# One load of constants, and inputs normalised in three groups of tiles, in a fused attention and mixture-of-experts kernel

**Profiler page.** The page is one execution under the profiler, slowest core; times in us unless marked ns, Lnnn a source line. Parts: engine busy times, 40 slices in busy tenths (PEclk is TensorE's granted clock), DMA queues, the critical chain, the costliest instruction groups (busy, mean ns, idle before and its releaser), DMA issues.

```text
span 446.0 us, 11236 instructions
## 1 busy us (share of the span) xinstructions
PE 387.2 (87%) x3614; PEld 271.4 (61%) x3614; DVE 355.2 (80%) x804; ACT 288.8 (65%) x606; POOL 271.3 (61%) x372
## 2 busy tenths in 40 slices
PE   0677899999999999999999999999985958988870
PEld 0444666767677667676767676776773844544450
DVE  5967989999999999999998999998978552433336
ACT  3598787778777777877777777878942134454310
POOL 2069766875886786778787687664657320334530
PEclk9999999999999999999999999999996796999896
DMA  8950939999920000000000000000872122334117
GB/s 214 256 215 2 146 49 321 271 313 279 272 70 0 0 0 0 0 0 0 0 0 0 0 0 0 1 1 3 327 312 94 47 83 62 111 97 122 49 30 259
DMA packets 33661, 44.65 MB, mean 100 GB/s; under 512 B 2906, under 2 KB 31071, under 8 KB 32736
## 3 DMA queue, kind: packets, MB, share of 16 engines
q1 hardware_dynamic: 24928, 33.76, 24.8%
q0 software_dynamic: 6608, 9.45, 9.7%
q10 hardware_dynamic: 2096, 1.07, 1.0%
HBM read 27.29 MB, written 23.27 MB: 113 GB/s over the span
## 4 chain that ended last, share of the span: by engine, by line
PE 68%; DVE 9%; issue 5%; DMA 5%; POOL 4%; ACT 4%; SPq 2%; another core or an unknown queue 1%; ACTq 1%; POOLq 0%; DVEq 0%
PE proj_ps L1006 18%; PE proj_ps L998 8%; PE pv_ps L1058 7%; PE score_ps L1035 7%; PE out_ps L1068 6%; PE headT_ps L1024 5%; PE probT_ps L1044 3%; PE score_ps L1024 3%; PE proj_ps L1224 2%; PE headT_ps L1224 2%; DMA cenf<-in_cen 2%; DMA wp_sb<-ybuf 1%; DVE arena L1389 1%; PE proj_ps L1172 1%
## 5 line engine op out<-in xcount | busy, mean ns | idle before, releaser
L1006 PE MATMUL proj_ps<-arena 128*128 128x512 f16 x384 | 100.0, 383 | 3.0 <-DVE arena L1419 3.0
L1427 DVE BATCH_NORM_STATS2 st<-rot 128x6 f32<-128x256 f32 x192 | 72.5, 418 | 10.5 <-ACT rot L724 9.9
L586 POOL TENSOR_TENSOR rot<-rot,cw 128x512 f32<-128x512 f32 x64 | 78.0, 1240 | 2.5
L724 ACT ACTIVATE rot<-proj_ps 128x512 f32<-128x512 f32 x96 | 56.1, 584 | 7.5 <-PE proj_ps L1006 5.9
L656 POOL DMA_INDIRECT ybuf<-arena,bslot x24 | 23.8, 991 | 47.3 <-DVE bslot L1686 21.8
L1006 PEld LDWEIGHTS proj_ps<-arena 128*128 (+1 forms) x384 | 32.5, 98 | 32.3 <-issue 3.8
L745 ACT ACTIVATE rot<-rot,cw 128x128 f32<-128x128 f32 x128 | 40.9, 391 | 11.3 <-POOL cw L580 10.7
L998 PE MATMUL proj_ps<-arena 128*128 128x512 f16 x192 | 46.7, 379 | 0.6 <-POOL arena L542 0.6
L592 POOL TENSOR_TENSOR reg<-reg,rinv 128x512 f32<-128x512 f32 x32 | 33.5, 1046 | 20.5 <-DVE rinv L1437 20.5
L1058 PEld LDWEIGHTS pv_ps<-reg,vv 64*128 64x128 f32 x512 | 31.1, 187 | 13.5 <-issue 9.5
L1068 PE MATMUL out_ps<-wp_sb,reg 128*128 128x256 bf16 x256 | 34.9, 282 | 4.4 <-DVE reg L1472 2.1
(11 more groups left out here) (254 smaller groups left out, 879.3 us busy)
## 6 DMA issues: line engine op xcount, KB each, us to landing
zbuf<-fill SPq DMA_DIRECT2D x1, 16576.5 KB, 62.3
arena<-in_wffn SPq DMA_DIRECT2D x4, 1536.0 KB, 13.4
arena<-zbuf SPq DMA_DIRECT2D x36, 64.2 KB
wkv_stage<-in_wkvN SPq DMA_DIRECT2D x1, 2048.0 KB, 15.3
wp_sb<-in_wpT POOLq DMA_DIRECT2D x1, 2048.0 KB, 16.2
wp_sb<-ybuf SPq DMA_DIRECT2D x8, 256.0 KB, 4.7
xs<-in_x SPq DMA_DIRECT2D x2, 512.0 KB, 5.3
vv<-in_wqN POOLq DMA_DIRECT2D x1, 1024.0 KB, 12.4
```

The lines of the kernel that those rows point to most:

```text
L586: gp.tensor_tensor(r, r, cw[:, 4 * i:4 * i + 4].unsqueeze(2).to_broadcast([P, 4, D]), ALU.mult)\
L724: act.activation(raw[c % 2][i], proj_ps[i % 2][:, :], ACT.Copy).then_inc(proj_evac, 1)
L1006: mm = pe.matmul(ps, lhs, w[kind][:, ch, 512 * b:512 * b + 512], start=(k == 0), stop=(k == 3))
L1427: ins = ve.bn_stats(st[:, 4 * i + h:4 * i + h + 2, :].rearrange("p h s -> p (h s)"), raw[c % 2][i][:, h * D:(h + 2) * D].rearrange("p (h d ...
```

**Timings so far.**

| what | value |
| --- | --- |
| median of the runs | 446.1 us |
| time of the profiled execution | 447.85 us |
| its span | 446.0 us |
| busy: TensorE, VectorE, ScalarE, GpSimd | 387.2, 355.2, 288.8, 271.3 us |
| 18.5 to 31 us, busy of 12.5: TensorE, VectorE, ScalarE, GpSimd | 10.02, 8.77, 9.76, 6.51 us |
| 31 to 45 us, busy of 14: the same | 10.57, 10.77, 11.71, 12.36 us |
| 58 to 71 us, busy of 13: the same | 13.00, 11.78, 10.83, 10.34 us |
| granted TensorE clock to 136 us | 1.00 |

**Task.**

```python
x = x + tanh(g_xattn) * attention(layernorm(x), ctx)   # ctx: context rows, keys and values of the cross part
x = x + tanh(g_ffn) * experts(layernorm(x))            # 16 experts, 2 picked for each token, and one shared

# attention: ln = LN(LN(x)) * w + b
# q, k, v, qx = fp8_round(clip(ln / in_scale)) @ W * w_scale    (q, qx: 16 heads; k, v: 8 heads; D = 128)
# kx, vx = ctx @ W_kv
# q, k, qx, kx are layer-normalised in each head
# out = fp8_round(concat(softmax(q k) v, softmax(qx kx) vx) / smooth) @ W_proj
```

**Patch.** The columns, the identity and the centring matrix become one array and one load; the row constants, the triangle and the slots another. x is laid out on the host so that a partition's rows are contiguous, and is loaded in three groups, tile 0, tiles 1 to 3, tiles 4 to 7. Statistics, root, Newton steps and normalising are done for each group by itself. Group 0 runs before anything else; group 1 is normalised behind the first grid and transposed in step 0, where folds 2 and 3 are now done as well; group 2 has its statistics and its normalising in step 0 and its transposes in step 1. The gates are computed in step 0. The table of the tanh is loaded ahead of its use. The buffer of the normalised rows lies in other banks of `rot`. `cols` and `rowc` hold on the host what the loads now bring together.

```diff
+XG = [(0, 1), (1, NT // 2), (NT // 2, NT)]
...
-        colv = sb("colv", [P, NCOL], F32)
-        rowv = sb("rowv", [P, NROWV], F32)
-        idf = sb("idf", [P, P], F32)
-
-        cenf = sb("cenf", [P, P], F32)
+        consts = sb("consts", [P, NCONST], F32)
+        colv, idf, cenf = consts[:, 0:NCOL], consts[:, NCOL:NCOL + P], consts[:, NCOL + P:NCONST]
+        tables = sb("tables", [P, NTABLE], F32)
+        rowv, trif = tables[:, 0:NROWV], tables[:, NROWV:NROWV + P]
+        slots = tables[:, NROWV + P:NTABLE].bitcast(U32)
...
-        xn = rot[:, 0:4, :].rearrange("p a b -> p (a b)")
+        xn = rot[:, 2:6, :].rearrange("p a b -> p (a b)")
...
-            for half in range(2):
-                sp.dma_start(xs[:, half * NHT * H:(half + 1) * NHT * H].rearrange("p (t d) -> p t d", t=NHT),
-                             x[half * NHT * P:(half + 1) * NHT * P, :].rearrange("(t p) d -> p t d", p=P))\
-                  .then_inc(ld_x[half], 16)
+            for i, (t0, t1) in enumerate(XG):
+                sp.dma_start(xs[:, t0 * H:t1 * H], x[:, t0 * H:t1 * H]).then_inc(ld_x[i], 16)
...
-                gp.wait_ge(xT_evac, 4)
+                gp.wait_ge(xT_evac, HC if isinstance(T, int) and T < NHT else 2 * HC)
...
-            act.dma_start(colv[:, :], cols).then_inc(ld_cols, 16)
-            act.dma_start(idf[:, :], ident).then_inc(ld_small, 16)
-            act.dma_start(cenf[:, :], cen).then_inc(ld_small, 16)
-            act.dma_start(rowv[:, :], rowc).then_inc(ld_route, 16)
-            act.dma_start(trif[:, :], tri).then_inc(ld_route, 16)
-            act.dma_start(slots[:, :], slot).then_inc(ld_route, 16)
+            act.dma_start(consts[:, :], cols).then_inc(ld_cols, 16)
+            act.preload_act_table(ACT.Tanh)
+            act.dma_start(tables[:, :], rowc).then_inc(ld_route, 16)
...
-            act.wait_ge(ld_small, 32)
             act.activation(cenb[:, :], cenf[:, :], ACT.Copy)
             act.activation(idb0[:, :], idf[:, :], ACT.Copy).then_inc(cen_done, 1)
             act.wait_ge(prep_done, 1)
-            root(0, tw[:, 0, :], tw[:, 1, :], tw[:, 2, :])
+
+            def inputs_root(i):
+                r = slice(*XG[i])
+                root(i, tw[:, 0, r], tw[:, 1, r], tw[:, 2, r])
+
+            inputs_root(0)
...
-            for j in range(2):
-                fold_high(j)
...
+            inputs_root(1)
+            for j in range(2):
+                fold_high(j)
...
-            inputs_out(0)
-            for j in range(2, 4):
-                fold_high(j)
...
                 if isinstance(n, int) and n == 0:
+                    for j in range(2, 4):
+                        fold_high(j)
+                    inputs_out(0)
+                if isinstance(n, int) and n == 1:
                     inputs_out(1)
...
                     evacuate(n, c, 1)
+                if isinstance(n, int) and n == 0:
+                    inputs_root(2)
...
-            pe.wait_ge(ld_small, 32)
-            pe.wait_ge(cen_done, 1)
-            for j in range(2):
-                fold(j)
+            pe.wait_ge(ld_cols, 16)
             pe.wait_ge(xn_done, 1)
...
-            input_transposes(0)
+            pe.wait_ge(cen_done, 1)
+            for j in range(2):
+                fold(j)
...
                 if isinstance(n, int) and n == 0:
+                    for j in range(2, 4):
+                        fold(j)
+                    input_transposes(0)
+                if isinstance(n, int) and n == 1:
                     input_transposes(1)
...
+                if isinstance(n, int) and n == 1:
+                    pe.wait_ge(xT_evac, 2 * HC)
...
-                if isinstance(n, int) and n == 0:
-                    pe.wait_ge(xT_evac, 2 * HC)
...
-            for j in range(2, 4):
-                fold(j)
...
-            def row_stats(t0, t1, loads=None):
+            def row_stats(t0, t1, load):
+                ve.wait_ge(load, 16)
                 for t in range(t0, t1):
-                    if loads and t % NHT == 0:
-                        ve.wait_ge(loads[t // NHT], 16)
                     ins = ve.bn_stats(tst[:, t, :], xs[:, t * H:(t + 1) * H])
...
+            def inputs_variance(i):
+                r = slice(*XG[i])
+                row_stats(*XG[i], ld_x[i])
+                ve.tensor_scalar(tw[:, 0, r], var[:, r], 1.0 + EPS, EPS * EPS, ALU.mult, ALU.add).then_inc(ln_in, 1)
+
+            def inputs_scale(i):
+                r = slice(*XG[i])
+                ve.wait_ge(ln_root, i + 1)
+                newton(tw[:, 2, r], tw[:, 0, r], tw[:, 4, r], tw[:, 5, r])
+                link(ve.scalar_tensor_tensor(tn[:, 1, r], mean[:, r], -1.0, tw[:, 2, r], ALU.mult, ALU.mult))
+
+            def output_gates():
+                ve.wait_ge(tanh_done, 1)
+                ve.tensor_scalar(gate[:, 0:1], th[:, 0:1], col("s_proj"), None, ALU.mult)
+                link(ve.tensor_copy(gate[:, 1:2], th[:, 1:2]))
+                link(ve.tensor_scalar(gate[:, 2:3], gate[:, 0:1], col("s_pin"), None, ALU.mult))
+
+            inputs_variance(0)
             ve.memset(oneh[:, :], 1.0)
             ve.memset(fill[:, 0:H], 0.0)
-            ve.wait_ge(tanh_done, 1)
-            ve.tensor_scalar(gate[:, 0:1], th[:, 0:1], col("s_proj"), None, ALU.mult)
-            link(ve.tensor_copy(gate[:, 1:2], th[:, 1:2]))
-            link(ve.tensor_scalar(gate[:, 2:3], gate[:, 0:1], col("s_pin"), None, ALU.mult))
-
-
-            row_stats(0, NT, ld_x)
-            var, mean = tmv[:, :, 1], tmv[:, :, 0]
-            ve.tensor_scalar(tw[:, 0, :], var, 1.0 + EPS, EPS * EPS, ALU.mult, ALU.add).then_inc(ln_in, 1)
-            ve.wait_ge(ln_root, 1)
-            newton(tw[:, 2, :], tw[:, 0, :], tw[:, 4, :], tw[:, 5, :])
-            link(ve.scalar_tensor_tensor(tn[:, 1, :], mean, -1.0, tw[:, 2, :], ALU.mult, ALU.mult))
+            inputs_scale(0)
...
-            rows_normal(0, 1)
-            rows_normal(1, NHT)
+            rows_normal(*XG[0])
+            inputs_variance(1)
...
-            for j in range(2):
-                fold_low(j)
...
             inputs_mag(0)
+            for j in range(2):
+                fold_low(j)
             ve.wait_ge(xmag_done, 1)
             ve.tensor_tensor(ys[:, :], xin[:, :], xm[:, :], ALU.add).then_inc(xbig_done, 1)
             ve.wait_ge(xbig_done, 1)
             ve.tensor_tensor(xq[:, 0:XW], ys[:, :], xm[:, :], ALU.subtract).then_inc(xgrid_done, 1)
-            rows_normal(NHT, NT)
+            inputs_scale(1)
+            rows_normal(*XG[1])
...
+                if isinstance(n, int) and n == 0:
+                    inputs_variance(2)
...
                 for j in next_folds(n, 1):
                     fold_low(j)
+                if isinstance(n, int) and n == 0:
+                    inputs_scale(2)
+                    rows_normal(*XG[2])
+                    output_gates()
...
-        "x": v["x"].reshape(TOK, H), "cols": cols, "rowc": rowc, "ident": np.eye(P, dtype=np.float32),
-        "cen": np.eye(P, dtype=np.float32) - np.float32(1.0 / D),
-        "tri": np.triu(np.ones((P, P), np.float32), 1), "slot": slot.astype(np.uint32),
+        "x": v["x"].reshape(NT, P, H).transpose(1, 0, 2).reshape(P, NT * H), "cols": cols, "rowc": rowc,
```

More of the change, by code:

```diff
@@ L73 @@
 NCOL = _n
+NCONST = NCOL + 2 * P
+NTABLE = NROWV + P + NT * TOPK
 BANKS = [("k", 0), ("q", 0), ("q", 1), ("v", 0),
@@ L133, in run_steps, with build @@
         step(n // 4, n % 4)
-def build(nc, x, cols, rowc, ident, cen, tri, slot, ctxT, wkvN, wqN, wkN, wvN, wqxN, wpT, rwT, wffn, out):
+def build(nc, x, cols, rowc, ctxT, wkvN, wqN, wkN, wvN, wqxN, wpT, rwT, wffn, out):
     ctx = ExitStack()
@@ L273, in build @@
         rws = sb("rws", [P, HC, NE], F32)
-        trif = sb("trif", [P, P], F32)
         trih = sb("trih", [P, P], F16)
         oneh = sb("oneh", [P, P], F16)
-        slots = sb("slots", [P, NT * TOPK], U32)
         fill = sb("fill", [P, ROW], F32)
@@ L334, in col @@
             return colv[:, a:a + 1]
-        ld_x = [sem("ld_x0"), sem("ld_x1")]
+        ld_x = [sem(f"ld_x{i}") for i in range(3)]
         ld_cols = sem("ld_cols")
-        ld_small = sem("ld_small")
         ld_ctx = sem("ld_ctx")
@@ L829, in row_root @@
                 r = slice(*ROWG[g])
-                root(1 + g, tw[:, 0, r], tw[:, 1, r], tw[:, 2, r])
+                root(3 + g, tw[:, 0, r], tw[:, 1, r], tw[:, 2, r])
             def rows_out(t):
@@ L1092, in router @@
                 if t0 == 0:
-                    pe.wait_ge(ld_route, 64)
+                    pe.wait_ge(ld_route, 32)
                 if t0 == 6:
@@ L1358, in _ @@
             ve.tensor_scalar(colv[:, a0:b0], colv[:, a0:b0], float(np.sqrt(D)), None, ALU.mult).then_inc(prep_done, 1)
+            var, mean = tmv[:, :, 1], tmv[:, :, 0]
+            def inputs_variance(i):
[13 more added lines that the diff above has]
+            inputs_variance(0)
             ve.memset(oneh[:, :], 1.0)
             ve.memset(fill[:, 0:H], 0.0)
-            ve.wait_ge(tanh_done, 1)
```

(18 more changed lines are left out.)

**Outcome.** New time over old: 1.0040, so close to no change.

The changed kernel took 448.71 us (median of 42 runs) against 446.86 us for the kernel before (42 runs taken beside them): the ratio is 1.0040, 95% interval 1.0026 to 1.0054, so 1.8 us slower. The profiled execution took 448.44 us with a span of 446.6 us (447.85 and 446.0 before).

What follows compares the result with a forecast made beforehand. TensorE bounds the running pipeline, but the change acts in the first 46 us, set by a chain of waits across engines. 5.8 us lost less 2.2 gained is 3.6, about 3.1 after slack: 449.2 us, range 444.5 to 452.5.

Steps and rivals of the forecast that it cites:

- The first grid is ready 2.2 us earlier.: Start of the kernel: one load of constants, landing near 5 us, brings the first grid near 16.2 instead of 18.41 us.
- From the grid to the head coefficients 5.8 us are lost.: Step 0: VectorE's added work delays ScalarE's root for the heads by 5.8 us from the grid; coefficients start at 36.6 us.
- the walk: Step 0 followed through with the earlier profile's durations, giving ScalarE's root for the heads 5.8 us later counted from the grid.
- GpSimd then works without a pause, so the loss stays, less some slack.: After step 0's coefficients, until ScalarE again waits for GpSimd: the loss of 3.6 us stays, about 3.1 after slack.
- The other side: the added work falls into VectorE's own waits.: Step 0: VectorE's 3.7 us idle absorbs most added work, only 1 us shows, giving 444.9 us.

**Why the prediction came out as it did.**

**The direction held, and the size to within 1.3 us.** The forecast was 3.1 us slower (449.2 us); measured were 1.8 us (448.71 against 446.86 us), and a change within 1% had been given 66%. The mechanism held too: an earlier start, and more lost than that inside step 0, by VectorE's work on the last four tiles (group 2).

**Main cause, shown.** Statistics, Newton steps and normalising of the last four tiles were put in the middle of the first projection step on VectorE, ahead of the low halves of weights that TensorE's folds wait for. From the first projection to GpSimd's head coefficients the kernel took 20.15 us; with that work left out it took 15.17, before the change 14.46. The earlier start brought 3.47 us. With that work left out, the whole kernel took 444.13 us (ratio to before 0.9929, 0.9897 to 0.9960). With nothing left out, but the Newton steps, normalising and gates behind two low halves, it took 444.41 us (0.9943, 0.9909 to 0.9977), and TensorE's scores of the second head step came 3.6 us earlier than in the changed kernel.

**"The first grid is ready 2.2 us earlier."** Mis-sized: it was 3.47 us (14.94 against 18.41). The single load of constants had landed at 3.87 us, not near 5, and the Newton steps began at 6.62 us, not 7.7; that is 1.1 of the 1.3 us.

**"From the grid to the head coefficients 5.8 us are lost."** From the first projection, which starts 0.15 us behind the grid, it was 20.15 - 14.46 = 5.69 us, but of other parts than the walk had. Against the kernel without group 2's work (15.17 us) and the one with Newton steps, normalising and gates behind the low halves (16.51 us), it splits into 0.7 us for folds, transposes and gates moved into the step, 1.3 us for the statistics, for which ScalarE waited 1.3 us in its order, and 3.6 us for Newton steps, normalising and gates ahead of the low halves. The forecast gave the latter 2.9 us of VectorE time. It lacked 1.25 us: two Newton operations took 0.56 and 1.01 us instead of 0.16, since GpSimd was in an operation of its own. That the total agreed to 0.1 us is partly luck.

**"GpSimd then works without a pause, so the loss stays, less some slack."** The loss at the coefficients was 2.2 us rather than 3.6, because of the larger gain ahead. GpSimd did work without a pause, from 35.24 to 47.99 us, and passed the 2.2 us on. But there was no slack: at the second head step's scores the loss was 2.7 us. TensorE ran at half clock until 38 us with the transposes of the last four tiles in that stretch, and ScalarE, fed by it, came later than GpSimd: GpSimd waited 0.59 us for ScalarE's root, up to 49.35 us, and 0.16 us at the same place before. With these transposes moved to the end of step 0 the growth was gone: from the coefficients to the scores it took 24.56 us, as before the change, and not 25.00. With the transposes in step 1 at full clock, in the kernels with group 2's statistics ahead or all its work left out, it took 24.55 and 24.54 us. So the 0.44 us came with the transposes and the half clock together. The forecast had no term for the clock. The 2.7 us then held up to the last normalised row (348.6 against 345.9 us).

**From 2.7 us on, the rest is open.** The medians differ by 1.8 us, the spans of the two profiles by only 0.6 (446.6 and 446.0). From the last normalised row to the end took 100.1 us in the one profile of before, 98.0 in the changed kernel, and 97.9 to 99.9 in the five variants (98.9 at most without the one that leaves work out). The changed kernel and the variants have the same instructions there, so profiles scatter by at least 1 us over this part; whether it is also shorter than before wasn't tested.

**"The other side: the added work falls into VectorE's own waits."** Not in the changed order. It came close to true in the order with the low halves first: there the kernel was 0.6% faster than before, a gain of 2.5 us where this reading gave 1.2.

**A step further cost as much.** With group 2's work put off by one step, to step 1, where ScalarE had been waiting 2.1 us, the coefficients came 4.8 us earlier, and still the kernel took 448.91 us, and the scores came 0.8 us later than in the changed kernel. Two Newton operations took 1.59 and 1.82 us beside GpSimd's operations of 4.07 and 1.89 us; that is 3.1 of the 5.6 us that this kernel lost against the changed one from the coefficients to the scores.

**What to carry to other kernels.**

Work that is moved off the start has to land where nothing waits behind it: look for what the next engine takes from this one, and put that first; two low halves ahead of the moved work turned 1.8 us lost into 2.5 us won. Then look at what GpSimd runs beside the new place: a VectorE operation of 0.16 us with two inputs in SBUF took up to 1.82 us, until GpSimd's operation ended. And when a forecast sum agrees, still compare its terms with the trace, since here the gain was forecast too small (2.2 for 3.5 us), and a cost forecast right in sum (5.8 for 5.7 us) had one term 1.25 us too small.

**What the runs showed of the hardware.**

Some VectorE operations wait for a running GpSimd operation to end. A tensor_tensor on 128x4 with both inputs in SBUF took 0.56 to 1.82 us beside GpSimd instead of 0.16, ending with GpSimd's operation to within 0.03 us. bn_stats and an operation with one input in PSUM took 0.17 us beside it. The Trainium skill, "SBUF — State Buffer", section "Who interferes with whom", states that a VectorE instruction with two SBUF inputs contends with a GpSimd instruction that reads SBUF and that the one that comes second fully blocks; the traces agree for the tensor_tensor. It also names tensor_scalar, in its 2-port modes. A 128x4 one of 1.01 us instead of 0.17 fits that, as does a 128x1024 one of 0.84 us instead of 0.43 while GpSimd issued a load, and no run here isolates it.

In the changed kernel TensorE's granted clock was 0.50 from 28 to 38 us, behind a wait of 2.28 us for VectorE, and four 128x512 matmuls took 1.83 and 1.91 us there, 1.03 at full clock: the level of 1.2 GHz instead of 2.4. In two other kernels it waited the same 2.28 us at the same point, and the clock stayed at 1.00: with the low halves first, through to the end of the stretch, and with the transposes at the end of step 0, up to 33 us. So the same wait did not always bring the low clock; why it did in the changed kernel is open.

The size of a small load said little about when it landed, beside 1 MB of x and 3 MB of weights on other queues: the centring matrix of 64 KB, issued third on its queue, took 7.92 us to land, and the one load of 158 KB that holds it, issued first, took 3.09 us. Whether the place on the queue or the load from the other queues made the difference was not tested.
